# Unread products taken out between the gates, and part of the routing arithmetic moved into a wait

## What was changed

The four unread products between the gates are taken out. The comparison of tile numbers with the experts' ends (`past`) moves behind the one-hots, and the sum of shares ahead of the wait for the row numbers. The count of ends per tile (`expert_f`), its cast and `expert_ready` move behind `index_ready`. `step` counts an operation on a semaphore and `settle` waits until all counted ones are done.

```diff
             step(tt(begins[:, :], ends[:, :], tiles_of[:, :], ALU.subtract))
-            step(tt(past[:, :, :], col(ord_s[:, 0:ET], NE - 1), row(ends[:, 0:NE - 1], ET), ALU.is_gt))
             settle()
             step(stt(place[:, :, :], col(begins[:, :], NT), float(P), place[:, :, :], ALU.mult, ALU.add))
-            step(nc.vector.tensor_reduce(expert_f[:, :], past[:, :, :], AX.X, ALU.add))
             settle()
             for c in range(TOP):
                 step(tt(chosen[:, c], pick[:, c], place[:, :, :].rearrange("p e t -> p t e"), ALU.mult))
-            nc.vector.tensor_copy(expert_i[:, :], expert_f[:, :]).then_inc(expert_ready, 1)
             settle()
...
                 step(tt(chosen[:, c], pick[:, c], comb[:, :, 0:NE], ALU.mult))
+            step(tt(past[:, :, :], col(ord_s[:, 0:ET], NE - 1), row(ends[:, 0:NE - 1], ET), ALU.is_gt))
+            settle()
+            step(nc.vector.tensor_reduce(share[:, :], chosen[:, :, :, :].rearrange("p c t e -> p (c t) e"), AX.X, ALU.add))
             dve.wait_ge(rows_ready, 1)
-            settle()
             step(nc.vector.tensor_copy(rows_f[:, :], rows_b[:, 0:ET]))
-            step(nc.vector.tensor_reduce(share[:, :], chosen[:, :, :, :].rearrange("p c t e -> p (c t) e"), AX.X, ALU.add))
             settle()
...
             nc.vector.nop().then_inc(index_ready, 1)
+            step(nc.vector.tensor_reduce(expert_f[:, :], past[:, :, :], AX.X, ALU.add))
+            settle()
+            nc.vector.tensor_copy(expert_i[:, :], expert_f[:, :]).then_inc(expert_ready, 1)
...
             outputs(NT - 1)
-            keep_busy(prbT_b[1][:, :], 1)
             logits(1, 2, 0)
             logits(1, 2, 1)
             turn_group(2, 2)
-            keep_busy(prbT_b[1][:, :], 1)
             logits(1, 2, 2)
-            keep_busy(prbT_b[1][:, :], 2)
             turn_group(2, 3)
             logits(1, 2, 3)
```

## The program it belongs to

```python
xf = x.reshape(-1, C)                               # 2048 x 128, after a layer norm
logits = jnp.einsum('nc,ec->ne', xf, router_w)      # 8 experts
probs = jax.nn.softmax(logits, axis=-1)
top_w, top_i = jax.lax.top_k(probs, TOP_K)          # 2 per token
top_w = top_w / jnp.sum(top_w, axis=-1, keepdims=True)
comb = jnp.einsum('nk,nke->ne', top_w, jax.nn.one_hot(top_i, E, dtype=xf.dtype))
h = jax.nn.gelu(jnp.einsum('nc,ech->enh', xf, w1), approximate=False)
y = jnp.einsum('enh,ehc->enc', h, w2)
out = jnp.einsum('ne,enc->nc', comb, y)
```

## Baseline

| what | before |
|---|---|
| median of 3 runs (lowest to highest) | 400.65 us (400.42 to 401.44) |
| profiled execution, its span | 402.56 us, 400.8 us |
| busy TensorE, VectorE, ScalarE, GpSimd | 82%, 57%, 45%, 34% |
| first gather on GpSimd starts | 283.09 us |
| the 39 gathers (L589) | 38.5 us busy, 39.7 us idle before them, 28.1 us of it ahead of the first |
| the 39 scatters (L600) | 39.3 us busy, 11.9 us idle before them |
| idle time of VectorE ahead of L1194, the first operation on the row numbers | 0.94 us |

### Its profile

How to read it: one execution, slowest core, us unless ns; L and a number is a source line. 1 busy time by engine, 2 the same in 40 slices (tenths; PEclk the granted TensorE clock), 3 DMA queues, 4 the chain that set the end, 5 groups by cost and what they waited for, 6 DMA issues and landing times.

```text
span 400.8 us, 8140 instructions
## 1 busy us (share of the span) xinstructions
PE 329.7 (82%) x2737; PEld 239.1 (60%) x2737; DVE 229.1 (57%) x702; ACT 181.3 (45%) x361; POOL 135.0 (34%) x169
## 2 busy tenths in 40 slices
PE   1898989889999999999999998922899888787800
PEld 1556556547676676665566665612598777777700
DVE  2738599497855522458588998679243423332206
ACT  8245424532565555344677776125144333333305
POOL 4110120120464620312201011100577777777720
PEclk9999999999999999999999999865799999999965
DMA  7910000000130433549333300100121111212236
GB/s 202 375 47 2 0 0 2 1 0 2 39 81 0 110 90 97 167 114 307 96 86 97 97 30 28 53 0 2 33 55 46 49 50 48 51 44 50 46 92 228
DMA packets 27177, 29.25 MB, mean 73 GB/s; under 512 B 4961, under 2 KB 21543, under 8 KB 26754
## 3 DMA queue, kind: packets, MB, share of 16 engines
q1 hardware_dynamic: 24642, 24.08, 19.7%
q0 software_dynamic: 2496, 4.66, 4.4%
HBM read 21.38 MB, written 7.80 MB: 73 GB/s over the span
## 4 chain that ended last, share of the span: by engine, by line
PE 28%; issue 9%; POOL 8%; DVE 7%; DMA 5%; ACT 1%; POOLq 0%; SPq 0%; DVEq 0%; ACTq 0%
PE bank L1239 20%; POOL arena L589 5%; PE bank L1496 5%; POOL expert_out L600 3%; DMA expert_out<-arena,to_i 2%; PE bank L1514 2%; DMA arena<-normed,from_i 2%; DMA shared<-expert_out 1%; DVE X L1228 1%; PE bank L1348 1%; DVE X L1233 1%; DVE shared L1189 1%; PE bank L1520 0%; PE bank L1594 0%; DVE arena L1223 0%
## 5 line engine op out<-in xcount | busy, mean ns | idle before, releaser
L606 ACT ACTIVATE arena<-bank 128x128 f32<-128x128 f32 (+1 forms) x71 | 23.1, 353 | 71.7 <-PE bank L1594 42.8
L552 POOL TENSOR_SCALAR veps<-mv 128x4 f32<-128x4 f32 x16 | 4.0, 250 | 149.2 <-DVE mv L815 95.7
L589 POOL DMA_INDIRECT arena<-normed,from_i x39 | 38.5, 986 | 39.7 <-DVEq L1204 28.1
L600 POOL DMA_INDIRECT expert_out<-arena,to_i x39 | 39.3, 1007 | 11.9 <-issue 10.7
L1239 PE MATMUL bank<-arena 128*128 128x128 f32 x312 | 41.5, 276 | 0.0
L1239 PE MATMUL bank<-w_s,arena 128*128 x312 | 41.2, 275 | 0.0
L1239 PE MATMUL bank<-W,spec 128*128 128x128 f32 (+1 forms) x128 | 37.4, 435 | 1.8 <-ACT arena L606 1.8
L1223 DVE COPY arena<-bank 128x128 f32<-128x128 f32 x39 | 11.3, 291 | 48.0 <-DMA expert_out<-arena,to_i 35.4
L1239 PEld LDWEIGHTS bank<-w_s,arena 128*128 128x128 f32 x312 | 38.0, 192 | 0.1
L1239 PEld LDWEIGHTS bank<-arena 128*128 128x128 f32 x312 | 37.8, 191 | 0.0
L1239 PE MATMUL bank<-xT,up_s 128*128 128x512 f32 x72 | 37.7, 605 | 0.0
(11 more groups left out here) (209 smaller groups left out, 640.1 us busy)
## 6 DMA issues: line engine op xcount, KB each, us to landing
w_s<-in_w SPq DMA_DIRECT2D x2, 1024.0 KB, 5.4
shared<-expert_out SPq DMA_DIRECT2D x8, 256.0 KB, 5.3
stack<-w_s SPq DMA_DIRECT2D x8, 192.0 KB, 2.7
shared<-stack SPq DMA_DIRECT2D x16, 96.0 KB
stack<-arena SPq DMA_DIRECT2D x8, 192.0 KB, 4.4
arena<-stack SPq DMA_DIRECT2D x16, 96.0 KB
w_s<-in_w SPq DMA_DIRECT2D x2, 768.0 KB, 8.2
X<-in_x_t SPq DMA_DIRECT2D x4, 256.0 KB, 7.6
```

The source lines that it names most:

```text
L589: nc.gpsimd.indirect_dma_start(ex[:, i % NX], None, normed[:, :], bass.IndirectOffsetOnAxis(ap=from_i[:, i:i + 1], axis=0)).then_inc(ex_lo ...
L600: nc.gpsimd.indirect_dma_start(expert_out[:, :], bass.IndirectOffsetOnAxis(ap=to_i[:, i:i + 1], axis=0), ey[:, i % 4], None, bounds_check= ...
L606: return nc.scalar.activation(dst, src, ACT.Copy)
```

## On the chip

About level: a run takes 0.43% less time than it did.

| | before | after |
|---|---|---|
| median of 17 runs each (lowest to highest) | 400.55 us (399.67 to 402.13) | 399.21 us (397.26 to 401.12) |
| ratio, 95% interval | | 0.9957 (0.9943 to 0.9971) |
| profiled execution, its span | 402.56 us, 400.8 us | 397.68 us, 395.9 us |
| first gather starts | 283.09 us | 278.63 us |
| last scatter starts | 383.33 us | 378.86 us |

The medians lie 1.34 us apart, or 0.33%. The ratio goes with the means, which are 400.76 and 399.02 us and so 1.74 us apart, or 0.43%. So the profiles show where time can go, and only the times of all runs show how much goes on average. From first gather to last scatter both take the same time: 383.33 - 283.09 = 100.24 us, and 378.86 - 278.63 = 100.23 us.

A forecast was written before the change was run, and what follows sets the result against it. Bounds: TensorE at the second layer's gates and VectorE's index chain, with GpSimd's expert loop behind. 400.65 less 1.1 less 0.9 to 2.1 us gives 397.4 to 398.7 us; predicted 398.5 us, 8 in 10 between 397.1 and 400.9 us.

The forecast's parts named there:

- The moved operations: VectorE's index chain: comparison and shares fit into its 0.94 us wait, the count runs after the index signal; 1.1 us off.
- What the first gather gains, the end should gain: Expert loop: GpSimd's gathers and scatters run almost without idle time from 283.09 us, so an earlier first gather shortens the whole.
- The products: Second layer's gates: without the unread products, last transposes start some 1.6 us sooner, gates perhaps 0.7 us more; counted 0.9 to 2.1 us.
- The bound of 2.1 us: Last logits: VectorE's own chain for routing the first half then binds, so they gain about 2.1 us at most.
- The branches of the clock: Gates, from clock 0.50: rises and holds, 2.1 us gained; falls before last gates, about 0.9 us; never rises, 1.3 us lost.

## Afterwards

### Why the prediction was right in direction and range, and where it erred

The forecast was 398.5 us, 2.15 us less; measured were 399.21 us, 1.34 us less by the medians (1.74 us by the means) and inside the range of 397.1 to 400.9 us. The main cause of the gain is the VectorE operations taken off the way to the index: moved alone, with the unread products kept, the kernel took 399.52 us against 400.76 (1.24 us, ratio 0.9969, 0.9954 to 0.9983). Taking out the products alone gave 0.39 us (400.37 against 400.76, ratio 0.9983, 0.9966 to 1.0001), which is not clear of no change.

- **The moved operations were to take 1.1 us off the path.** Right: in every profile the stretch from the last maximum of the logits to the first gather takes 19.69 to 19.71 us with the operations moved and 20.71 to 20.73 us without, 1.0 us less, and the median fell by 1.24 us. The comparison (0.44 us) and the shares (0.42 us) fit into VectorE's wait for the row numbers and end 0.13 us before it copies them. The count and cast run after the index signal, in the profile ahead of the first gather and not during the first gathers as foreseen, and do not delay it. They put off the expert numbers, but TensorE's first transpose of a gathered tile waited for its gather, not for them.
- **What the first gather gains, the end should gain.** Right as far as the last scatter: from first gather to last scatter every profiled execution took 100.06 to 100.40 us, whatever came before. After it, until the first combined rows, the wait for the last transfers varied from 6.5 to 8.2 us between profiled executions, so a single profile's end shows a shift of 1 us badly.
- **The products were to give 0.9 to 2.1 us, by what the clock would do.** This step was mis-sized: 0.39 us came by the medians (0.7 us by the ratio, with an interval from nothing to 1.4 us). The bound of 2.1 us was somewhat high. At a clock held at 1.00, by small unread products put where TensorE waits, VectorE took up the last logits 9.83 us after the transposes of the second of the four groups with the four products and 8.08 us after them without, 1.75 us apart, and without the products its own routing of the first half bound, as the prediction said.
- **The branches of the clock began in the wrong place.** The prediction took the 0.50 it read at 252 to 254 us, in an execution 2.0 us above the median, for the usual start of the gates, and asked whether the clock would rise without the products. That execution had a mean granted clock of 0.949, and 46 others of the kernel before had 0.950 to 0.959, so its half clock there was probably not the usual case; where the clock fell in those 46 is not on record, so this is not shown. In both profiled executions of the changed kernel, and in that without the products alone, it was at 1.00 when the gates began and fell among them: in one at 252 to 254 us, with eight gate passes (the products of one group with the gate weights) then at 1.85 us for 1.03; in another at 256 to 258 us, almost too late to matter. In the first, the logits came 260.15 - 250.41 = 9.74 us after the transposes: the removal's 1.75 us was all but gone. Without the products alone, where the clock fell at 254 to 256 us, they came after 9.24 us, and 0.6 us was left. A start at full clock that is lost on the way, with a gain between nothing and 1.75 us, was none of the three branches, and it draws the average down.
- **That it is the clock, and not a limit further on,** is shown by the kernel that keeps the change and puts small unread products where TensorE waits anyway. Two profiled executions on one chip run alike up to the second group's transposes; with the waits filled the clock is 1.00 through the gates, eight gate passes take 1.03 us and not 1.85 us, and both the last logits and the first gather come 1.65 us sooner. The times point the same way, 398.14 against 399.24 us, spread over 1.0 us instead of 2.4 us, but the two ratios to the kernel before (0.9907 to 0.9941 and 0.9918 to 0.9963) overlap, so what the filled waits gain on average is not settled.

The Trainium skill, "TensorE: Matmul & The Clock Gate", Part 1, calls the warm-up of the clock run-variable: the same kernel measured 6, 11 or 14 slow matmuls before the clock rose. The traces here bear on the fall of the clock instead, and it varies too: two executions of the changed kernel lost the clock at 252 to 254 us and at 256 to 258 us, and its times ran from 397.24 to 401.12 us.

The share of executions that lose the clock early was not counted, as only a profiled one shows where it falls; the 0.39 us is therefore not derived; only three executions, with 1.75, 0.6 and 0.1 us of the gain left at the gates, are shown.

### What to carry to other kernels

Unread products that hold the clock belong in TensorE's waits, where they cost the routing nothing here (8.08 us from the transposes to the last logits with them, and 8.08 us without them in the execution that kept the clock until the last gates): put ahead of ready work they cost 1.75 us of this routing, and without any the clock fell among the gates in all three profiled executions. Before pricing a stretch at the clock that one profile shows, compare that execution's time with the median: here it was 2.0 us above, and its half clock at the gates was probably not what the kernel usually did. Operations that only a later step needs can move into a wait at no cost if their sum fits, as 0.86 us did into 0.94 us.

### What the runs showed that was not expected

The clock fell without TensorE standing idle for long. In the execution of the changed kernel that lost it at 252 to 254 us, the longest idle stretch of TensorE from 246 us until then is 0.53 us, and the trace has TensorE busy for 2.90 of 4.00 us from 246 us on, 1.91 of 2.00 and 1.84 of 2.00 us:

```profile
246.00:250.00 4.00, 2.90 (x46) 1.00 0.17 65
250.00:252.00 2.00, 1.91 (x18) 1.00 0.16 62
```

With the waits filled the same stretches show 3.73, 1.97 and 2.00 us, and the clock stayed at 1.00 until TensorE stood idle after the gates.

It also fell in one execution and held in another after the same work. In the profiled execution of the kernel before, the clock fell between 250 and 252 us, ahead of the first of the four products that the change takes out (252.21 us):

```profile
246.00:250.00 4.00, 3.07 (x48) 1.00 0.19 70
250.00:252.00 2.00, 1.74 (x10) 0.70 0.00 0
```

In the changed kernel, whose work up to there is the same, it held:

```profile
246.00:250.00 4.00, 3.07 (x49) 1.00 0.20 70
250.00:251.00 1.00, 0.74 (x6) 1.00 0.00 0
251.00:252.00 1.00, 1.00 (x13) 1.00 0.00 0
```

So the products taken out did not cause this difference, though the two profiles show it as a gain. The second group's transposes and the last maximum of the logits in the kernel before:

```profile
250.93 1.06 PE L1348 MATMUL bank<-id_s,CT 128*128 128x128 f32 x4
...
262.38 0.22 DVE L941 TENSOR_REDUCE lmax<-bank 128x8 f32<-128x64 f32 x1 [1.50 <-PE bank L1239]
```

These two rows start 11.45 us apart, against 9.83 us with the same four products at a steady clock. Of the 4.46 us by which the first gather starts sooner in the changed profile, this fall accounts for 1.62 us, the products taken out for 1.75 us, the moved operations for 1.00 us, and 0.09 us was there before the gates (transposes at 250.93 and 250.84 us).
